# Experts' gathers six pieces ahead, two batches in turn, and a ranking without a loop

**Trace summary.** The page is one execution under the profiler, slowest core; times in us unless marked ns, Lnnn a source line. Parts: engine busy times, 40 slices in busy tenths (PEclk is TensorE's granted clock), DMA queues, the critical chain, the costliest instruction groups (busy, mean ns, idle before and its releaser), DMA issues. The chain is left out here.

```text
span 2960.3 us, 39365 instructions
## 1 busy us (share of the span) xinstructions
PE 1976.9 (67%) x13752; PEld 943.6 (32%) x13752; DVE 1748.0 (59%) x3276; ACT 1249.0 (42%) x2471; POOL 879.7 (30%) x1122
## 2 busy tenths in 40 slices
PE   0349999999996207775874037746069999647913
PEld 0212222222223206664543026633012222335613
DVE  2658999999982571112753731125868788454853
ACT  0206888888883103233551013313006666314721
POOL 0100000000000116672741037751245554022942
PEclk9779999999998558897885569977569999868956
DMA  4241121222211302230002012224102222000001
GB/s 130 85 137 44 48 72 48 67 52 63 56 39 53 100 13 41 41 45 13 2 2 57 1 18 44 46 36 156 40 11 59 68 67 69 31 1 1 2 0 29
DMA packets 136172, 139.78 MB, mean 47 GB/s; under 512 B 25296, under 2 KB 90961, under 8 KB 135985
## 3 DMA queue, kind: packets, MB, share of 16 engines
q1 hardware_dynamic: 107248, 118.04, 14.2%
q0 software_dynamic: 28736, 19.30, 4.8%
HBM read 69.01 MB, written 67.73 MB: 46 GB/s over the span
## 5 line engine op out<-in xcount | busy, mean ns | idle before, releaser
L631 DVE TENSOR_REDUCE aa_partial<-aa_psA 128x1 f32<-128x1024 f32 x512 | 601.9, 1219 | 70.0 <-PE aa_psA L563 70.0
L674 ACT ACTIVATE aa_e<-aa_psS 128x512 f32<-128x512 f32 x1024 | 553.7, 597 | 184.2 <-PE aa_psS L580 182.9
L580 PE MATMUL aa_psS<-aa_qt,aa_kt 98*128 98x512 bf16 x1024 | 316.0, 386 | 3.9 <-ACT aa_e L674 3.9
L593 PE MATMUL aa_psO<-aa_e,aa_vh 128*32 128x512 f32 x2048 | 273.7, 606 | 0.5 <-ACT aa_ot L680 0.4
L2347 DVE TENSOR_REDUCE ca_partial<-ca_psA 128x2 f32<-128x784 f32 x256 | 240.8, 971 | 43.5 <-PE ca_psA L2212 38.2
L2404 ACT ACTIVATE ca_e<-ca_psS 128x512 f32<-128x512 f32 x384 | 204.8, 600 | 81.1 <-PE ca_psS L2229 80.9
L2152 POOL DMA_INDIRECT ca_g<-c_records,ca_idxT x192 | 182.1, 949 | 147.9 <-DVE ca_idxT L2342 76.8
L536 POOL COPY aa_vh<-aw_vtok 128x144 f32<-128x144 f32 x32 | 10.1, 317 | 677.8 <-PE aa_psO L593 677.7
L561 PE MATMUL aa_psA<-aa_kt,aa_qt 48*128 48x512 bf16 x512 | 160.6, 387 | 5.5 <-DVE aa_partial L631 5.5
L563 PE MATMUL aa_psA<-aa_kb,aa_qb 48*128 48x512 bf16 x512 | 160.6, 387 | 0.0
L580 PEld LDWEIGHTS aa_psS<-aa_qt,aa_kt 98*128 98x128 bf16 x1024 | 62.1, 97 | 287.1 <-ACT aa_e L674 254.8
(11 more groups left out here) (500 smaller groups left out, 3978.9 us busy)
## 6 DMA issues: line engine op xcount, KB each, us to landing
aa_qt<-a_q_parts SPq DMA_DIRECT2D x32, 384.0 KB
a_sums<-aa_ot SPq DMA_DIRECT2D x32, 256.0 KB, 2.1
c_sums<-ca_ot SPq DMA_DIRECT2D x32, 256.0 KB, 2.0
c_records<-cq_rec SPq DMA_DIRECT2D x4, 1600.0 KB, 6.7
a_q_parts<-ar_part SPq DMA_DIRECT2D x24, 256.0 KB
a_q_parts<-aq_part SPq DMA_DIRECT2D x24, 256.0 KB, 3.2
a_k_parts<-aq_part SPq DMA_DIRECT2D x24, 256.0 KB, 3.5
aa_kt<-a_k_parts SPq DMA_DIRECT2D x64, 96.0 KB
```

The lines of the kernel that those rows point to most:

```text
L580: pe.matmul(psS[:, n % 3, :], kt[0:FULL_ROWS, u, r, t * P:(t + 1) * P], qt[0:FULL_ROWS, u, r, q * 512:(q + 1) * 512], start=True, stop=Tru ...
L593: ins = pe.matmul(psO[at:at + 32, :], vh[:, p % 2, TILES * r + t, :], e[:, (n + 2 * r + q) % RING, :], start=(t == 0), stop=(t == TILES - 1))
L631: dve.tensor_reduce(partial[:, p % 2, m:m + 1], psA[:, use % 2, :], AX.X, ALU.max, negate=True).then_inc(a_taken, 1)
L674: act.activation(e[:, n % RING, :], psS[:, n % 3, :], ACT.Exp).then_inc(e_ready, 1)
```

**Old kernel.**

| what | us |
|---|---|
| median of three runs | 2964.94 |
| the profiled execution | 2962.11 |
| its span in the trace | 2960.3 |
| busy: PE / DVE / ACT / POOL | 1976.9 / 1748.0 / 1249.0 / 879.7 |
| POOL idle before the scatters of f1e / f2e, until VectorE's product with the gate | 44.5 / 36.4 |
| PE idle before the transposes of f1e / f2e, until a gather landed | 55.0 / 57.4 |

**Task.**

```python
def _L0_ffn_ref(x, router_w, w1, b1, w2, b2):          # x: 4 x 1024 x 128 here
    capacity = max(1, int(Sz * CAP_FACTOR / E) + 1)    # 257
    scores = jax.nn.softmax(jnp.einsum('bsd,ed->bse', x, router_w), axis=-1)
    scores_t = jnp.swapaxes(scores, 1, 2)
    gate_vals, sel_idx = jax.lax.top_k(scores_t, capacity)
    b_idx = jnp.arange(Bz)[:, None, None]
    tokens = x[b_idx, sel_idx]
    h = jnp.einsum('becd,edh->bech', tokens, w1) + b1[None, :, None, :]
    h = jax.nn.gelu(h, approximate=False)
    y = jnp.einsum('bech,ehd->becd', h, w2) + b2[None, :, None, :]
    gated = y * gate_vals[..., None]
    out = jnp.zeros_like(x).at[b_idx, sel_idx].add(gated)
    return out
...
x = x + _L0_attn_a_ref(_layernorm(x), ...)
x = x + _L0_ffn_ref(_layernorm(x), ...)
x = x + _L0_attn_b_ref(_layernorm(x), ...)
x = x + _L0_ffn_ref(_layernorm(x), ...)
...
```

**Patch.** The 33 rounds of the ranking are written out one by one, and their results go straight into `best` and `where`, without the copies through `top` and `idx`. In the experts' stage GpSimd issues the gathers of six pieces first, and behind the scatters of a piece the gathers of the piece six further on, with four gather buffers as before. Pieces of two batches take turns, so a scatter waits for the one two pieces before, by one semaphore for each of the two. The rests of batches 0 and 1 are added at pieces 20 and 24, and those of batches 2 and 3 at the end, that of batch 3 through another PSUM tile.

```diff
--- before.py
+++ after.py
@@ -827,7 +827,8 @@
         Passed.sem = main.sem("passed")
         got, own = main.sem("got"), main.sem("own")
         env.gathered = [nc.alloc_semaphore(f"gathered{k}") for k in range(4)]
-        env.scattered, env.rest_got = nc.alloc_semaphore("scattered"), nc.alloc_semaphore("rest_got")
+        env.scattered = [nc.alloc_semaphore(f"scattered{k}") for k in range(2)]
+        env.rest_got = nc.alloc_semaphore("rest_got")
         env.experts_run = 0
         with nc.Block() as block:
             @block.sync
@@ -1104,11 +1105,6 @@
             first = st.sb("first", [P, FULL, PAIRS])
             rest = st.sb("rest", [ROWS, 2])
             row_base = st.sb("row_base", [ROWS, 1])
-            ABREAST = 3
-            WIDTH = ABREAST * 8
-            assert ROUNDS % ABREAST == 0
-            top = st.sb("top", [ROWS, WIDTH])
-            idx = st.sb("idx", [ROWS, WIDTH], mybir.dt.uint32)
             psW = st.ps("psW", [PAIRS, T])
             psI = st.ps("psI", [P, 2, 2, FULL, ROWS])
             psF = st.ps("psF", [P, 2, FULL, PAIRS])
@@ -1137,18 +1133,13 @@
                     ins.then_inc(rounds_own, 1)
                     dve.wait_ge(rounds_own, 1)
 
-                    with dve.Fori(0, ROUNDS // ABREAST) as r:
-                        for k in range(ABREAST):
-                            n = r * (2 * ABREAST + 2) + 2 * k
-                            dve.max(top[:, k * 8:(k + 1) * 8], work[:]).then_inc(rounds_own, 1)
-                            wait_alone(dve, rounds_own, n + 2)
-                            dve.max_index(idx[:, k * 8:(k + 1) * 8], top[:, k * 8:(k + 1) * 8], work[:])
-                            dve.match_replace(work[:], top[:, k * 8:(k + 1) * 8], work[:], TAKEN).then_inc(rounds_own, 1)
-                            wait_alone(dve, rounds_own, n + 3)
-                        dve.tensor_copy(best[:, ds(r * WIDTH, WIDTH)], top[:]).then_inc(rounds_own, 1)
-                        dve.tensor_copy(where[:, ds(r * WIDTH, WIDTH)], idx[:]).then_inc(rounds_own, 1)
-                        wait_alone(dve, rounds_own, r * (2 * ABREAST + 2) + 2 * ABREAST + 3)
-
+                    for n in range(ROUNDS):
+                        top = best[:, 8 * n:8 * n + 8]
+                        dve.max(top, work[:]).then_inc(rounds_own, 1)
+                        dve.wait_ge(rounds_own, 2 * n + 2)
+                        dve.max_index(where[:, 8 * n:8 * n + 8], top, work[:])
+                        dve.match_replace(work[:], top, work[:], TAKEN).then_inc(rounds_own, 1)
+                        dve.wait_ge(rounds_own, 2 * n + 3)
 
                     last = CAPACITY - 1
                     ch(dve.tensor_copy(where_f[:], where[:]))
@@ -1223,7 +1214,8 @@
         with Stage(nc, name + "e") as st:
             GRAINS = PAIRS
             AHEAD = 4
-            at = lambda n: (n // EXPERTS, n % EXPERTS)
+            LEAD = AHEAD + 2
+            at = lambda n: (n // (2 * EXPERTS) * 2 + n % 2, n % (2 * EXPERTS) // 2)
             wt = env.later
             w1, w2, b1, b2, b2_rows = wt.w1, wt.w2, wt.b1, wt.b2, wt.b2_rows
             g = st.sb("g", [P, AHEAD, FULL * D])
@@ -1249,16 +1241,22 @@
              rt_ready, xr_ready, rh_ready, hr_ready, hR_ready, ry_ready, yr_ready, spots_ready,
              r_ready, r_added, cleared, rest_ready) = (st.sem(n) for n in names)
             gathered, scattered, rest_got = env.gathered, env.scattered, env.rest_got
-            GOT0, SCATTERED0, REST0 = (env.experts_run * 16 * x for x in (FULL * GRAINS // AHEAD, FULL * GRAINS, 1))
+            GOT0, SCATTERED0, REST0 = (env.experts_run * 16 * x for x in (FULL * GRAINS // AHEAD, FULL * GRAINS // 2, 1))
             env.experts_run += 1
             back = [st.sem(f"back{b}") for b in range(B)]
-            ADD_AT = {22: 0, 25: 1, 28: 2}
+            ADD_AT = {20: 0, 24: 1}
+
+            def landed(eng, n):
+                eng.wait_ge(scattered[n % 2], SCATTERED0 + 16 * FULL * (n // 2 + 1))
+
+            def rest_place(b):
+                return psH[:].rearrange("p u x -> p (u x)") if b == B - 1 else psR[:]
 
             with nc.Block() as block:
                 @block.sync
                 def _(sp):
                     for b in range(B):
-                        sp.wait_ge(scattered, SCATTERED0 + 16 * FULL * EXPERTS * (b + 1))
+                        sp.wait_ge(scattered[b % 2], SCATTERED0 + 16 * FULL * EXPERTS * (b // 2 + 1))
                         sp.dma_start(batch(env.X, b), tokens(total, b)).then_inc(back[b], 16)
 
                 @block.gpsimd
@@ -1271,7 +1269,7 @@
                             pool.indirect_dma_start(g[:, n % AHEAD, f * D:(f + 1) * D], None, normed, bass.IndirectOffsetOnAxis(
                                 ap=idxT[:, e, f * B + b:f * B + b + 1], axis=0)).then_inc(gathered[n % AHEAD], 16)
 
-                    for n in range(AHEAD):
+                    for n in range(LEAD):
                         gather(n)
                     pool.wait_ge(rest_ready, 1)
                     pool.indirect_dma_start(gr[:], None, normed,
@@ -1279,14 +1277,15 @@
                     for n in range(GRAINS):
                         b, e = at(n)
                         pool.wait_ge(yg_ready, n + 1)
-                        if n >= 1:
-                            pool.wait_ge(scattered, SCATTERED0 + 16 * FULL * n)
+                        if n >= 2:
+                            landed(pool, n - 2)
                         for f in range(FULL):
                             pool.indirect_dma_start(total, bass.IndirectOffsetOnAxis(ap=idxT[:, e, f * B + b:f * B + b + 1], axis=0),
-                                                    yg[:, n % 3, f * D:(f + 1) * D], None, compute_op=ALU.add).then_inc(scattered, 16)
-                        if n + AHEAD < GRAINS:
-                            gather(n + AHEAD)
-                    pool.wait_ge(scattered, SCATTERED0 + 16 * FULL * GRAINS)
+                                                    yg[:, n % 3, f * D:(f + 1) * D], None, compute_op=ALU.add).then_inc(scattered[n % 2], 16)
+                        if n + LEAD < GRAINS:
+                            gather(n + LEAD)
+                    for k in range(2):
+                        landed(pool, GRAINS - 1 - k)
 
                 @block.tensor
                 def _(pe):
@@ -1341,10 +1340,12 @@
                     def rest_spread(b):
                         pe.wait_ge(yr_ready, 1)
                         pe.wait_ge(spots_ready, b + 1)
-                        if b >= 1:
+                        if b == B - 1:
+                            pe.wait_ge(h_taken, GRAINS * HK)
+                        elif b >= 1:
                             pe.wait_ge(r_added, b)
                         for j in range(TILES):
-                            ins = pe.matmul(psR[:, j * D:(j + 1) * D], spots[:, b % 2, j * P:(j + 1) * P], yr[:], start=True, stop=True)
+                            ins = pe.matmul(rest_place(b)[:, j * D:(j + 1) * D], spots[:, b % 2, j * P:(j + 1) * P], yr[:], start=True, stop=True)
                         ins.then_inc(r_ready, 1)
 
                     if later is not None:
@@ -1367,6 +1368,7 @@
                             rest_outputs(2 * (n - 15) + 1)
                         if n in ADD_AT:
                             rest_spread(ADD_AT[n])
+                    rest_spread(B - 2)
                     rest_spread(B - 1)
 
                 @block.scalar
@@ -1422,7 +1424,7 @@
                         out = yg[:, n % 3, :].rearrange("p (f d) -> p f d", d=D)
                         dve.wait_ge(y_ready, n + 1)
                         if n >= 3:
-                            dve.wait_ge(scattered, SCATTERED0 + 16 * FULL * (n - 2))
+                            landed(dve, n - 3)
                         dve.tensor_tensor(out, psY[:, n % 2, 0:FULL * D].rearrange("p (f d) -> p f d", d=D),
                                           b2[:, e, :].unsqueeze(1).broadcast_to([P, FULL, D]), ALU.add).then_inc(y_taken, 1)
                         dve.wait_ge(y_taken, n + 1)
@@ -1439,7 +1441,7 @@
                         dve.wait_ge(r_ready, b + 1)
                         dve.wait_ge(back[b], 16)
                         xb = batch(env.X, b)
-                        dve.tensor_tensor(xb, psR[:].rearrange("p (j d) -> p j d", d=D), xb, ALU.add).then_inc(r_added, 1)
+                        dve.tensor_tensor(xb, rest_place(b).rearrange("p (j d) -> p j d", d=D), xb, ALU.add).then_inc(r_added, 1)
 
                     for n in range(GRAINS):
                         finish(n)
@@ -1458,6 +1460,7 @@
                             add_rest(ADD_AT[n])
                             if ADD_AT[n] + 2 < B:
                                 mark(ADD_AT[n] + 2)
+                    add_rest(B - 2)
                     add_rest(B - 1)
```

**Forecast.** It expected POOL nearly saturated in the experts stages and VectorE alone on the ranking's path. Savings of 32 + 24 + 9 + 11 = 76 us, less 2 for the tail, made 74 us: 2890 us, range 2868 to 2916.

**Outcome.** New time over old: 0.9621, so faster.

The changed kernel takes 2852.29 us, the median of four runs from 2844.86 to 2860.6, against 2965.61 us before in the same comparison: a ratio of 0.9621, 95% interval 0.9591 to 0.965, or 113 us less. The prediction had the direction and named both places of the gain, but the time lies 16 us under its range of 2868 to 2916. The profiled execution of the changed kernel took 2860.6 us, the longest of its four.

The account below looks back on a forecast made before the run.

Parts of the forecast that it names:

- the ring of the prediction: Experts stages: gather of piece n+4 waits behind scatter of piece n; six ahead gives two more pieces of slack.
- POOL saturated, 190 us a stage: Experts stages after first scatter begins: 26 pieces at 6.42 us, 167 us, plus six scatter pairs at 3.8 us, 23 us.
- 8 us of waits in each stage: Experts stages: waits at the start and at VectorE's additions of the rest, added to 190 us, giving 198 us.
- The ranking, 9 and 11 us: Both rankings, VectorE alone on the path: written-out rounds at 2.39 us instead of 2.68 and 2.73 save 9 and 11 us.
- The tail, 2 us: End of the experts stages: two batches come back at the very end, costing 1 to 2 us.
- Two scatters in flight slowing each other: Rival, experts stages: scatters and gathers' landing slow, 8.5 us a piece, some 30 us more each, about 3005 us; slower: 0.02.

**Why the prediction was right in direction and too small.**

The prediction said 74 us less, 2890 us with a range of 2868 to 2916; measured are 113 us less, 2852.29 us, and the stretches of the traces add up to 109, so that 35 us were missing. Two of its terms were mis-sized, the waits it added to the experts stages and the ranking's rounds.

The main cause of the 113 us is that the gathers, issued six pieces ahead instead of four, no longer wait for the chain of the pieces in front of them. With the lead alone the kernel took 2914.53 us against 2965.22, 50.7 us less, and POOL's wait for VectorE's product in the first experts stage fell from 44.5 to 0.9 us. This was the ring of the prediction: a gather is issued only behind the scatter four pieces earlier, must land, and passes TensorE, ScalarE and VectorE before its own scatter. It was right. The second cause is the ranking: written out alone it made the kernel 35.3 us faster. The third is what the batches in turns add on top of the lead: with the lead alone the two experts stages took 203.3 and 201.0 us from first to last scatter, in the changed kernel, with lead and turns, 188.7 and 188.6, another 14.6 + 12.4 = 27 us, and the wait for the landing of the scatter before, 16.5 us in the first stage with the lead alone, is gone. Turns without the lead gained nothing (2967.24 us). Lead and ranking make 50.7 + 35.3 = 86 us, and the 27 us that the stages show on top of them make the 113. Lead and turns without the ranking were not run by themselves, so that the third part is read from the traces.

**POOL saturated, 190 us a stage: right.** The prediction counted 26 whole pieces at 6.42 us and six pairs of scatters at 3.8 us. The stages took 188.7 and 188.6 us. The prediction gave all of this to the lead, though, and did not say that it needs the turns: with the lead alone the last pairs of scatters stand 5.8 to 6.0 us apart, not 3.8, and the stage takes 203.3 us. In POOL's groups after the change, both of the first stage and the scatters of the second, there is little left but work and the 0.3 us between instructions (the mean of one in ns stands behind the busy time):

```profile
L1283 POOL DMA_INDIRECT f_total<-f1e_yg,f_idxT x64 | 102.7, 1605 | 19.5 <-issue 19.2 <-DMA f_total<-f1e_yg,f_idxT 0.3
L1269 POOL DMA_INDIRECT f1e_g<-f_normed,f_idxT x52 | 52.5, 1010 | 15.8 <-issue 15.2 <-DMA f_total<-f1e_yg,f_idxT 0.3 <-PE f1e_psG L1297 0.3
...
L1283 POOL DMA_INDIRECT f_total<-f2e_yg,f_idxT x64 | 103.1, 1611 | 21.1 <-issue 19.2 <-DVE f2e_yg L1432 1.9
```

In the first stage 102.7 + 52.5 + 19.5 + 15.8 = 190.5 us, which to 0.3 us is the stretch of 188.7 us and the 1.55 us of the last scatter itself. This is POOL's time for issuing and not the transfers' own: a scatter's instruction lasts 1.58 us, its landing comes 3.3 us after its issue by the median. The Trainium skill, in "Perfetto Trace Analysis" under "DMA Instruction — SWDGE (GPSIMD)", says that such an instruction's profiled end is the end of writing descriptors and not of moving data; the trace agrees by these two numbers. Nor is the gain one of TensorE's clock: in the second stage its 981 matmuls were busy for 161.52 us before, and for 159.39 us in the changed kernel with the ranking's increments put back, nearly as long, and yet the stage took 188.8 us instead of 222.0.

**8 us of waits in each stage: wrong.** Added on top for the start and for VectorE's additions of the rest, they did not show: POOL waited 0.9 us (three times the 0.3 us that lie between any two instructions) and 1.9 us for other engines and landings, and even with these the stages came to 190.2 us each at the end of the last scatter, no more than was counted for work alone. That is 16 of the missing 35 us. There was slack for the additions. The timeline of VectorE around the second addition, changed kernel:

```profile
1243.96 0.42 DVE L1432 TENSOR_TENSOR f1e_yg<-f1e_yg,f_gateT 128x256 f32<-128x256 f32 x1
1245.47 1.23 DVE L1444 TENSOR_TENSOR main_X<-f1e_psR,main_X 128x1024 f32<-128x1024 f32 x1 [1.09 <-PE f1e_psR L1348]
1246.61 0.73 DVE L1437 TENSOR_SCALAR f1e_spots<-fw_tokens,f1e_local 32x1024 f32<-32x1024 f32 x1
1249.96 0.42 DVE L1428 TENSOR_TENSOR f1e_yg<-f1e_psY,fw_b 128x256 f32<-128x256 f32 x1 [2.62 <-PE f1e_psY L1317]
...
1257.44 0.42 DVE L1428 TENSOR_TENSOR f1e_yg<-f1e_psY,fw_b 128x256 f32<-128x256 f32 x1 [6.60 <-DMA f_total<-f1e_yg,f_idxT]
```

The addition and the marking fit between two products, and one piece later VectorE is so far ahead that it waits 6.60 us for a scatter to land and free its buffer. Here VectorE waits for POOL and not POOL for VectorE.

**The ranking, 9 and 11 us: the mechanism half seen, the size wrong.** Measured are 16.6 and 18.2 us. The prediction took the round within a pass of the loop, 2.39 us, as the round's work and counted only the loop's end as removable. But the loop's `wait_alone` puts an increment of a semaphore behind every wait on a register's value, and the rewriting, whose waits are on constants, drops it with the loop. With these increments put back into the written-out rounds, and nothing else, a round takes 2.39 us again instead of 2.17 and the kernel 2868.85 us instead of 2852.29. That is 0.22 us x 32 rounds x 2 rankings, 14 us; the traces show 7.6 + 7.4 = 15 us. The loop's end was counted rightly: with the increments in place and no loop the rankings took 76.7 and 76.6 us, 9.0 and 10.8 less than the 85.7 and 87.4 before. The trace before had shown the gap, though not its cause. Between two MAX8 that start at 1019.68 and 1022.07 us it has

```profile
1020.51 0.08 DVE L1145 MATCH_VALUE_LOAD f1k_idx<-f1k_top,f1k_work 64x8 f32 x1
...
1021.25 0.67 DVE L1146 MATCH_REPLACE8 f1k_work<-f1k_top,f1k_work 64x512 f32<-64x512 f32 x1
```

and the instructions of the round last 0.69 + 0.08 + 0.68 + 0.06 + 0.67 = 2.18 us of the 2.39. The rest lies behind the two waits: from MAX8's start to the next instruction 0.83 us, and from MATCH_REPLACE8's to the next MAX8 0.82, where the written-out round has 0.73 and 0.71.

**The tail, 2 us: right.** Two batches coming back at the end cost 0.7 and 0.8 us. **Two scatters in flight slowing each other: did not happen.** The median from a scatter's issue to its landing is 3.3 us before and after, that of a gather 2.5, and a piece took 6.41 us and not the 8.5 that the prediction allowed for.

The forecast of 74 us and the 109 us by the traces thus differ by 15 us in the ranking, 18 us in the stages (16 of waits, the rest because the 190 us count to the end of the last scatter and the stretch to its start) and 2 us in small stretches. The medians differ by 4 us more than the traces' stretches, less than the spread of the runs.

**What to carry to other kernels.**

Where one engine issues the gather of a later piece behind the scatter of an earlier one, divide the time of that ring by the number of pieces ahead and compare it with the engine's own work per piece: once the lead makes the ring the shorter, the engine's work alone is the time, as long as no other wait comes between, and small waits elsewhere vanish into the slack rather than add up. Here, by an estimate, 229.7 us over 31 steps from piece to piece are 7.4 us each, a ring of some 30 us with four pieces ahead; with six it comes to 5 us a piece, under GpSimd's own 6.42. Removing one wait uncovers the next, so two changes can be worth more together than apart, and one of them nothing alone. In a chain of dependent instructions on one engine, subtract the instructions' own durations from the interval before taking the interval as work; what is left over can be bookkeeping that the rewriting removes.

**What the runs showed of the hardware.**

A semaphore increment as an instruction of its own, standing between a wait and the instruction that follows, delayed that instruction on VectorE by 0.11 us each time (0.84 against 0.73 us, 0.82 against 0.71 us from start to start).

TensorE's clock went with the time of the experts' stage only while the ring stood. These are the stretches from first to last scatter of the first stage, in the kernel before and in the changed one; the first busy time is TensorE's, PEclk, the mean granted clock as a share of the 2.4 GHz level, the third number from the end:

```profile
1118.20:1347.90 229.70, 169.55 (x981) 141.83 (x981) 33.35 (x72) 64.93 (x156) 156.75 (x120) 0.87 0.28 41
```

```profile
1101.80:1290.50 188.70, 154.49 (x981) 130.69 (x981) 32.11 (x71) 64.08 (x156) 153.66 (x115) 0.95 0.32 46
```

In the second stage of the kernel before, the 981 matmuls were busy for 161.52 us at 0.91 and the stage took 222.0 us; with the ranking alone written out the first stage took 226.0 us with 164.06 us of matmuls at 0.90, and the second 221.4 with 161.80 at 0.91. So among these four stretches, whose experts' stage is the same, it got shorter with TensorE's time, which is part of the ring. With GpSimd as the bound it does not: in the changed kernel with the ranking's increments put back the stages took 188.4 us with 153.50 us of matmuls at 0.95, and 188.8 with 159.39 at 0.91. No run changed the clock by itself, and why it differed stays open. Less waiting alone does not explain it: with the turns but four pieces ahead TensorE was without matmuls for 54 of 226.6 us in the second stage, at 0.86, and in the kernel before for 60 of 222.0 us, at 0.91.
